# A graph network on one core: edge-weight sums per node spread over two rounds and returned in two pieces

## The diff under test

The nine steps are no longer placed two to a group in round 0. Steps 0 to 3 are done by VectorE in iterations 3 to 6 of round 0, one in each; steps 4 and 5 in iteration 1 of round 1, and steps 6, 7 and 8 in iteration 2 of round 1. (Iteration g reduces group g and finishes group g-1, then does its steps.) GpSimd makes the copy for a group first and then the fetches assigned to that group. The store and read-back are done twice: after four steps for the nodes of groups 0 to 2, after nine for the rest. GpSimd waits for the first read-back before its copy for group 0 of round 1, and for the second before its copy for group 3 of round 1.

```diff
--- before.py
+++ after.py
@@ -172,7 +172,8 @@
         tails_out, pairs_out = sem("tails_out"), sem("pairs_out")
         idx_summed, idx_made = sem("idx_summed"), sem("idx_made")
         he_in = [sem("he_in0"), sem("he_in1")]
-        he_summed, he_out, he_back = sem("he_summed"), sem("he_out"), sem("he_back")
+        he_summed, he_out = sem("he_summed"), sem("he_out")
+        he_back = [sem("he_back0"), sem("he_back1")]
         counted = sem("counted")
         total_made, total_summed, flag_made = sem("total_made"), sem("total_summed"), sem("flag_made")
         scaled_ready = sem("scaled_ready")
@@ -237,6 +238,12 @@
         LN_MEAN, LN_SQUARE, LN_VAR, LN_END = 9, 11, 40, 44
         WT = [12, 14, 16, 18]
         IDX = 75
+        HE_FIRST, HE_GROUPS = 4, 3
+        HE_FETCH = {(0, 1): (0, 1), (0, 4): (2,), (0, 5): (3,), (1, 0): (4, 5), (1, 1): (6, 7), (1, 2): (8,)}
+        HE_STEPS = {(0, 3): (0,), (0, 4): (1,), (0, 5): (2,), (0, 6): (3,), (1, 1): (4, 5), (1, 2): (6, 7, 8)}
 
         at = {}
 
@@ -496,8 +503,8 @@
                     if t < 2:
                         i.then_inc(state_ready, 1)
                         v.wait_ge(state_ready, t * NG + g)
-                    if t == 0 and fast:
-                        for k in range(2 * g - 2, min(2 * g, NHB)):
+                    if fast:
+                        for k in HE_STEPS.get((t, g), ()):
                             sum_weights(k)
 
             base = link.count[0]
@@ -574,15 +581,15 @@
                 g.wait_ge(idx_made, 2)
                 g.wait_ge(products_out, 10)
                 g.wait_ge(dve, at["state0"])
-                for n in range(NG):
-                    for k in range(2 * n - 2, min(2 * n, NHB)):
-                        if k >= 0:
+                for t in range(3):
+                    for n in range(NG):
+                        if (t, n) == (1, 0):
+                            g.wait_ge(he_back[0], 16)
+                        elif (t, n) == (1, HE_GROUPS):
+                            g.wait_ge(he_back[1], 16)
+                        x1_state_half(t, n)
+                        for k in HE_FETCH.get((t, n), ()):
                             fetch_weights(k)
-                    x1_state_half(0, n)
-                g.wait_ge(he_back, 16)
-                for t in range(1, 3):
-                    for n in range(NG):
-                        x1_state_half(t, n)
             link.count[0] = base
             with g.Else():
                 g.wait_ge(dve, at["ones"])
@@ -1012,16 +1019,30 @@
             sp.wait_ge(flag_made, 1)
             general = sp.value_load(flag_i[0:1, 0:1], min_val=0, max_val=1)
             with sp.If(general == 0):
-                whole = 128 * (NHB - 1)
+                def whole(k, n):
+                    sp.dma_start(he_nodes[D * 128 * k:D * 128 * (k + n)].rearrange("(k p d) -> p k d", p=128, d=D),
+                                 he_acc[:, D * k:D * (k + n)].rearrange("p (k d) -> p k d", d=D)).then_inc(he_out, 16)
+
+                def back(lo, hi, h):
+                    sp.dma_start(state[:, lo:hi, F:F + 1],
+                                 he_nodes[lo * P:hi * P].rearrange("(b p o) -> p b o", p=P, o=1),
+                                 allow_slow_non_contiguous=True).then_inc(he_back[h], 16)
+
+                mid = GROUPS[HE_GROUPS][0]
+                sp.wait_ge(he_summed, HE_FIRST)
+                whole(0, HE_FIRST)
+                sp.wait_ge(he_out, 16)
+                back(0, mid, 0)
                 sp.wait_ge(he_summed, NHB)
-                sp.dma_start(he_nodes[0:D * whole].rearrange("(k p d) -> p k d", p=128, d=D),
-                             he_acc[:, 0:D * (NHB - 1)].rearrange("p (k d) -> p k d", d=D)).then_inc(he_out, 16)
-                sp.dma_start(he_nodes[D * whole:].rearrange("(p d) -> p d", d=D),
-                             he_acc[0:NWIN - whole, D * (NHB - 1):]).then_inc(he_out, 16)
-                sp.wait_ge(he_out, 32)
-                sp.dma_start(state[:, :, F:F + 1], he_nodes[0:N].rearrange("(b p o) -> p b o", p=P, o=1),
-                             allow_slow_non_contiguous=True).then_inc(he_back, 16)
-                sp.wait_ge(he_back, 16)
+                whole(HE_FIRST, NHB - 1 - HE_FIRST)
+                sp.dma_start(he_nodes[D * 128 * (NHB - 1):].rearrange("(p d) -> p d", d=D),
+                             he_acc[0:he_size(NHB - 1), D * (NHB - 1):]).then_inc(he_out, 16)
+                sp.wait_ge(he_out, 48)
+                back(mid, NB, 1)
+                sp.wait_ge(he_back[0], 16)
+                sp.wait_ge(he_back[1], 16)
             with sp.Else():
                 for k in range(4):
                     if k > 0:
```

## What the kernel has to compute

```python
x = x + _L0_gnn_ref(relu(_layernorm(x)), edge_index, W, b)      # round 0
h = relu(_layernorm(x))
def _L1_gnn_ref(hv, he, src, dst, ...):
    for t in range(2):                                          # rounds 1 and 2
        feat = concatenate([hv[dst], hv[src], he], axis=1)
        act = feat @ W_msg[t].T + b_msg[t]
        a = segment_sum(act, dst, num_segments=n_nodes)
        hv = gru_cell(a, hv, W_ih[t], W_hh[t], b_ih[t], b_hh[t])
    return hv
```

## Where the time went without the edit

| | us |
|---|---|
| time before, median of 3 (lowest, highest) | 429.57 (428.97, 429.67) |
| the profiled execution's own time | 429.81 |
| its span in the trace | 428.0 |
| TensorE busy with matmuls | 351.3 (82%) |
| VectorE busy | 274.1 (64%) |
| 194 to 270.5 us (round 0): TensorE, VectorE, GpSimd busy | 65.23, 51.23, 9.22 of 76.5 |
| 270.5 to 349.5 us (round 1): TensorE, VectorE, GpSimd busy | 77.84, 30.48, 9.08 of 79 |
| 349.5 to 428 us (round 2): TensorE, VectorE, GpSimd busy | 70.41, 23.21, 4.67 of 78.5 |

### Profiler output for the unedited kernel

One profiled execution on the slowest core, in us unless ns is written; L12 is line 12 of the kernel. 1 busy time (PEld: TensorE's weight loads), 2 busy tenths in 40 slices (PEclk: granted clock), 3 DMA queues, 4 the chain that ended last, 5 costly groups with the idle time before them and its releaser, 6 DMA issues.

```text
span 428.0 us, 8967 instructions
## 1 busy us (share of the span) xinstructions
PE 351.3 (82%) x3680; PEld 296.2 (69%) x3680; DVE 274.1 (64%) x628; ACT 159.6 (37%) x441; POOL 34.9 (8%) x59
## 2 busy tenths in 40 slices
PE   0575787787687698499979786999999999999993
PEld 0453555444444554299978776899999889999992
DVE  5679998999999999722776688323444450223333
ACT  3134494775466366511111011233233312332332
POOL 6000000000000000040112210100000110000000
PEclk9999699999999989979989898999999999999997
DMA  4350000000000000010011100100000000000001
GB/s 115 84 154 4 0 2 2 0 2 2 2 2 0 2 2 2 0 51 2 2 51 51 49 5 1 3 2 2 2 2 2 1 2 2 14 13 10 4 13 32
DMA packets 17819, 7.36 MB, mean 17 GB/s; under 512 B 11774, under 2 KB 17252, under 8 KB 17774
## 3 DMA queue, kind: packets, MB, share of 16 engines
q1 hardware_dynamic: 17102, 4.60, 4.7%
q0 software_dynamic: 672, 2.14, 1.9%
HBM read 5.92 MB, written 2.46 MB: 20 GB/s over the span
## 4 chain that ended last, share of the span: by engine, by line
PE 45%; DVE 45%; ACT 3%; issue 3%; POOL 2%; DMA 1%; SPq 0%; DVEq 0%; ACTq 0%
PE ps L893 27%; DVE phase L303 14%; DVE phase L305 8%; PE ps L878 4%; PE ps L879 3%; PE ps L778 2%; PE ps L864 2%; POOL stage L564 2%; DVE phase L269 2%; DVE phase L279 2%; DVE phase L280 2%; DVE stage L475 1%; PE ps L760 1%; PE ps L765 1%; PE ps L787 1%
## 5 line engine op out<-in xcount | busy, mean ns | idle before, releaser
L893 PE MATMUL ps<-phase,counts 125*128 125x192 bf16 (+1 forms) x1875 | 178.1, 253 | 4.8 <-DVE phase L386 3.3
L893 PEld LDWEIGHTS ps<-phase,counts 125*128 125x128 bf16 x1875 | 167.5, 101 | 9.0 <-DVE phase L386 3.4
L631 ACT ACTIVATE counts<-ps 128x900 bf16<-128x900 f32 x87 | 80.0, 920 | 61.5 <-PE ps L778 61.2
L778 PEld LDWEIGHTS ps<-phase 128*128 128x128 bf16 x1044 | 53.1, 112 | 65.6 <-DVE phase L305 58.6
L778 PE MATMUL ps<-phase 128*128 128x75 bf16 x1044 | 65.4, 226 | 31.8 <-DVE phase L305 31.8
L303 DVE TENSOR_TENSOR phase<-stage,phase 128x1500 bf16<-128x1500 bf16 x87 | 81.1, 932 | 2.5 <-PE ps L778 2.2
L680 ACT COPY phase<-ps 128x125 f32<-128x125 f32 x75 | 19.9, 266 | 130.0 <-PE ps L864 67.9
L424 DVE TENSOR_REDUCE phase<-ps 125x256 f32<-125x768 f32 (+2 forms) x21 | 18.3, 871 | 70.1 <-PE ps L893 63.5
L305 DVE TENSOR_TENSOR phase<-phase 128x900 bf16<-128x900 bf16 x87 | 53.9, 619 | 0.0
L787 PE MATMUL ps<-counts,identb 128*128 128x450 bf16 x174 | 52.4, 384 | 0.2 <-ACT counts L631 0.2
L461 DVE TENSOR_TENSOR phase<-phase 125x256 f32<-125x256 f32 (+2 forms) x14 | 5.6, 398 | 43.0 <-ACT phase L701 43.0
(11 more groups left out here) (121 smaller groups left out, 315.5 us busy)
## 6 DMA issues: line engine op xcount, KB each, us to landing
xs<-in_x SPq DMA_DIRECT2D x1, 781.2 KB
out<-xs SPq DMA_DIRECT2D x5, 125.0 KB
edge_pairs<-in_dst SPq DMA_DIRECT2D x1, 402.5 KB
edge_pairs<-in_edge_weight SPq DMA_DIRECT2D x1, 402.5 KB
edge_pairs<-in_dst SPq DMA_DIRECT2D x1, 402.0 KB
edge_pairs<-in_edge_weight SPq DMA_DIRECT2D x1, 402.0 KB
counts<-in_dst SPq DMA_DIRECT2D x1, 384.0 KB
counts<-in_src SPq DMA_DIRECT2D x1, 384.0 KB
```

The source lines that it names most:

```text
L631: act(counts[:, :, GD * g:GD * (g + 1)].rearrange("p b (k n) -> p b k n", k=2), ps_win[g % 2][:, :, 0:HALF * KEYS].rearrange("p k (b n) -> ...
L778: last = mm(o, hot_s[:, q, w // J, :, w % J], hot_k[:, q, w // J, :, w % J].rearrange("p (b d) -> p b d", b=NB), start=True, stop=True, sk ...
L893: last = mm(ps_sum[(t * NG + g) % 2][:, n, 0:width], counts[0:P, s, k * P:k * P + 128], parts[t % 2][0:P, s, 0:width], start=(s == 0 and n ...
```

## Expected

TensorE was taken to set the pace in rounds 0 to 2, standing still only where VectorE is late with reduced sums. -8.5 + 4.5 + 0.5 + 13.5 = +10, less about 1 for faster halves: 438.5 us, range 433 to 444.

## Measured

Change in run time: +1.0%.

The changed kernel takes 434.25 us (median of 4, 432.68 to 435.21) beside 429.47 us for the kernel before (median of 4, 428.97 to 429.67). The ratio is 1.0103, 95% interval 1.0083 to 1.0124: slower by 1.0%, or 4.8 us. The profiled executions have spans of 431.9 and 428.0 us.

A forecast was written before the change was run, and what follows sets the result against it.

The forecast's parts named there:

- All four terms: Rounds 0 and 1: -8.5 us in round 0, +4.5 and +13.5 us for two new waits, +0.5 us for a crowded copy.
- faster halves: Store and read-back in halved transfers: less about 1 us in the forecast sum.
- The gain in round 0: Round 0: copies first and at most one step in an iteration bring its end 8.5 us earlier.
- The first new wait: Start of round 1: store and read-back overhang the last group's finish, group 0's copy is late; 4.5 us idle TensorE, slow clock behind.
- The crowded copy at group 2: Round 1, group 2: a crowded copy adds 0.5 us.
- The second new wait: Round 1, group 3: late ninth step, then store, read-back and copy ahead of the reduction; 12 us idle, 1.5 us slow clock.

## Looking back

### Why the prediction was right in direction and wrong in size

The forecast was 438.5 us, slower by 9 us; measured was 434.25 us, slower by 4.8 us: inside the range of 433 to 444 us that I gave, but about half of the forecast change. The main cause of the outcome is that GpSimd's copy for group 3 of round 1 waits for the second read-back of the weight sums, which cannot start before the ninth step, done only in the iteration just before it. With the second read-back sent elsewhere and not waited for, and everything else left in place, the kernel took 424.23 us. With all nine steps back in round 0 and the return still in two pieces it took 422.82 us. The change's good half, the work taken out of the way in round 0, is real, and this wait more than eats it.

The gain and both waits came where they were forecast. What failed is their size, that of the second wait above all (13.5 us forecast, 10.8 measured), then that of the first (4.5 and 2.6). All four terms missed to the same side, and the 1 us that the forecast took off for faster halves covered only a small part of it. The terms measured below come from one profiled execution of each kernel.

**The gain in round 0** was forecast as 8.5 us and was 9.4 us (68.7 to 59.3 us from the reduction of group 1 to the passage into round 1). The forecast named the copy behind the fetches, the slow clock after the waits and VectorE's load together. Before the run that turned only the order of copy and fetches I gave that order 2 to 4 us. That was wrong: this kernel took 422.22 us beside 430.05, 7.8 us less. With the copy first, two steps a group and the return in two pieces, round 0 took 62.6 us, 6.1 less than before; spreading the steps gained the other 3.3 us (59.3). Most of that is lost again in round 1 (81.6 us beside 79.0, the second wait aside), and as a whole the spread kernel took 424.23 us even with the second read-back not waited for, no less than the 422.22 us of the turned order alone.

**The first new wait**, for the read-back ahead of round 1, was forecast as 4.5 us of idle time with the slow clock behind it. It cost about 2.6 us: round 1 took 81.6 us with the second read-back not waited for, beside 79.0 before (any cost of the steps in round 1 is in that difference). The 4.5 us fit a return of 8 to 9 us less the 4 us in which VectorE finishes the last group. The return took 6.9 us (257.50 to 264.40), and stood out over the finish by only 2.9 us. The step that failed is that nothing was taken off for TensorE's own work in this place: once the last group was finished, at 261.50 us, TensorE had 33 matmuls to do, and they took 4.57 us at a granted clock of 0.63 (2.96 us at 1.00 before) while the read-back, the copy and the reduction went on. Only 0.55 us of idle time was left for the reduced sums, which came 5.1 us after the start of these matmuls; before, TensorE had passed this place in 2.8 us, and the difference of 2.3 us is most of the 2.6. The 3.61 us of idle time just ahead of the 33 matmuls is a wait for the last group's state and not for the read-back; it lies before the cut and is counted in the 9.4 us of round 0.

**The crowded copy at group 2** was forecast as 0.5 us and cost nothing. It held the reduction by some 1.6 us (TensorE's sums were ready at about 287.9 us, the reduction started at 289.46), but TensorE's blocks kept coming 3.1 us apart.

**The second new wait** was the right mechanism and the term most out of size: 12 us idle and 1.5 us of slow clock were forecast, 8.1 us idle and some 2.6 us of slow clock measured (round 1 took 92.4 us, and 81.6 with this wait gone: 10.8 us). Three parts of the 12 us were too large.

- The ninth step was to end 3.5 us after the reduction was due. It ended 1.9 us after (302.14 and 300.2 us). Of the 1.6 us between the two, 1.1 are a slip in the forecast's own sum: a step of 1.25 us, a fetch of 3.5 us and another step of 1.25 us, less the 3.6 us that VectorE is free before the reduction, make 2.4 us and not 3.5. The rest is the fetch, there 2.6 us after its start (298.26 to 300.86 us); I had taken the median of 3.5 us, but eight of the nine fetches are of 128 rows, and the last one has 20.
- Store and read-back were to take 8 to 9 us and took 7.0 (302.18 to 309.21). In the kernel before, whole, they took 10.4.
- TensorE was to have a little over 1 us to spare. It had 3.0 us from the moment the reduction was due, of which the reduction itself needs 1.0, so 2.0. The kernel before has the same 2.0 us in its trace: its reduction of group 2 ran from 295.13 to 296.09 us, and TensorE's next block until 298.09:

```profile
295.81 2.28 PE L893 MATMUL ps<-phase,counts 125*128 125x192 bf16 x25
```

With the measured parts the sum closes: 1.9 (step) + 7.1 (return) + 1.1 (copy) + 1.0 (reduction) - 3.0 (the next block) = 8.1 us.

On the return, halving the transfers saved more than I allowed. The store went from 5.1 us (260.43 to 265.55) to 3.4 us (257.50 to 260.87) with half of its 12-byte pieces, the read-back from 5.3 us for 3125 words to 3.5 us for 1500. By my estimate from these two sizes each transfer has a fixed part of 1.7 to 1.9 us; it gives 3.5 and 3.7 us for the second piece (532 pieces, 1625 words), which took 3.5 and 3.5. The Trainium skill, "DMA: Bandwidth & Descriptors", Anatomy of one DMA, puts the fixed part of a transfer issued by GpSimd at about 2.0 us, most of it the completion. The transfers here are issued by SyncE, and their estimate lies a little below that.

Added up in the traces, -9.4 + 2.6 + 10.8 = +4.0 us from the first cut on (229.7 beside 225.6 us), and the medians differ by 4.8.

### What to carry to other kernels

When work is moved later to relieve a crowded stretch, ask for each piece of it when its result must be back, counted through the whole return (here 1.9 + 7.1 + 1.1 us), and not only whether the engine has idle time there: VectorE had 3.6 us a group free in round 1, and the steps themselves cost little, but their result was due for the very next reduction. Where one engine issues both, put the short operation that the critical path needs ahead of the long one that it does not: one copy moved ahead of two fetches was worth 1.8% alone (430.05 to 422.22 us), and no kernel here that also moved steps into round 1 was faster than that. Try the simple half of a change by itself first. Size a wait for a transfer from the row of that very transfer, and take off what the waiting engine still has to do beside it.

### What the runs showed of the hardware

Idle time of TensorE cost more than itself, but not always. After waits of 8.14, 3.61 and 2.33 us the next blocks ran slower (25 matmuls in 3.99 us beside 2.28, 33 in 4.57 beside 2.96, 25 in 3.29 and 3.91 beside 2.31); the granted clock behind the longest of these waits was 0.54. After the three waits of 0.52 us in the kernel with all steps in round 0 and the copy first they ran at full clock (2.31 us). The length of a wait alone did not tell what followed it. A wait of 3.56 us at the same place was followed by 16 matmuls in 1.52 us in the changed kernel, and in 2.77 us in the one with all steps in round 0. A wait of 2.07 us left the next 25 matmuls at 2.31 us there, while after 2.33 us in the kernel before they took 3.29 and 3.91. With the last five steps left out, the 33 matmuls behind a wait of 2.18 us took their usual 2.96 us, and the block behind one further wait of 1.89 us took 3.23 us.
